# The last stage of a two-layer graph, attention and expert block, with each tile's chain spread over four turns

**Profiler page.** One profiled execution on the slowest core, in us unless ns is written; L12 is line 12 of the kernel. 1 busy time (PEld: TensorE's weight loads), 2 busy tenths in 40 slices (PEclk: granted clock), 3 DMA queues, 4 the chain that ended last, 5 costly groups with the idle time before them and its releaser, 6 DMA issues. The chain is left out here.

```text
span 4669.0 us, 65973 instructions
## 1 busy us (share of the span) xinstructions
PE 3492.9 (75%) x18715; PEld 2894.8 (62%) x18715; DVE 2822.6 (60%) x7961; ACT 1446.4 (31%) x3679; POOL 2519.9 (54%) x2788
## 2 busy tenths in 40 slices
PE   0396787787778767999368377777877777777777
PEld 0275666666666666888368366666666666666665
DVE  5454666566666553000665577777777777777775
ACT  0152111111111132333123344444444444444443
POOL 0004777777777602221530666666666676666662
PEclk9998999999999859999689677877778787777777
DMA  3103333333333314665334322222222222222221
GB/s 122 27 31 93 101 102 100 101 100 101 100 100 102 89 56 163 233 234 191 111 116 136 86 77 74 79 76 75 72 76 77 77 77 69 81 75 78 77 74 22
DMA packets 271845, 447.40 MB, mean 96 GB/s; under 512 B 50544, under 2 KB 193355, under 8 KB 271627
## 3 DMA queue, kind: packets, MB, share of 16 engines
q0 software_dynamic: 94752, 264.28, 20.4%
q1 hardware_dynamic: 176987, 181.84, 12.1%
HBM read 386.02 MB, written 66.36 MB: 97 GB/s over the span
## 5 line engine op out<-in xcount | busy, mean ns | idle before, releaser
L1785 POOL DMA_INDIRECT e_messages<-att_table,e_sources x882 | 866.5, 982 | 310.0 <-issue 264.9
L785 POOL DMA_INDIRECT b_messages<-sup_table,b_sources x882 | 854.7, 969 | 286.2 <-issue 225.7
L948 PE MATMUL b_agg<-b_messages,b_spread 128*128 128x256 f32 x1764 | 481.8, 442 | 191.6 <-DMA b_messages<-sup_table,b_sources 191.6
L948 PEld LDWEIGHTS b_agg<-b_messages,b_spread 128*128 128x128 f32 x1764 | 393.7, 226 | 279.7 <-issue 190.2
L2226 PE MATMUL e_aggps<-e_messages,e_spread 128*128 128x260 f32 x1764 | 474.0, 435 | 10.9 <-DVE e_messages L2030 10.9
L2226 PEld LDWEIGHTS e_aggps<-e_messages,e_spread 128*128 128x128 f32 x1764 | 383.6, 221 | 110.5 <-issue 27.9
L1768 POOL TENSOR_SCALAR e_rootin<-e_norm 128x1 f32<-128x1 f32 x147 | 220.1, 1497 | 309.8 <-ACT e_squares L1887 152.7
L1266 POOL DMA_INDIRECT d_rows<-xe_table,slot_token x112 | 105.9, 945 | 408.9 <-PE d_turn L1306 259.1
L845 DVE TENSOR_SCALAR b_spread<-node,e_dst,e_weight 128x128 f32<-128x128 f32 x882 | 235.7, 359 | 104.1 <-PE b_agg L948 74.7
L2029 DVE TENSOR_TENSOR e_messages<-e_messages,e_ex 128x2304 f32<-128x2304 f32 x98 | 250.3, 2554 | 50.0 <-ACT e_ex L1856 50.0
L1295 DVE TENSOR_TENSOR d_y<-d_down,d_w 128x512 f32<-128x512 f32 x56 | 38.8, 692 | 386.9 <-PE d_down L1327 386.9
(11 more groups left out here) (441 smaller groups left out, 7895.5 us busy)
## 6 DMA issues: line engine op xcount, KB each, us to landing
d_w<-L_ffn_down SPq DMA_DIRECT2D x56, 640.0 KB, 5.0
d_w<-L_ffn_up SPq DMA_DIRECT2D x56, 514.0 KB, 3.8
conv<-c_conv SPq DMA_DIRECT2D x49, 384.0 KB, 2.8
e_conv<-conv SPq DMA_DIRECT2D x49, 384.0 KB
y_table<-d_y SPq DMA_DIRECT2D x56, 256.0 KB, 2.2
b_messages<-sup_table,b_sources POOLq DMA_INDIRECT x882
e_messages<-att_table,e_sources POOLq DMA_INDIRECT x882
att_table<-c_table SPq DMA_DIRECT2D x49, 134.0 KB, 2.0
```

Source lines behind the costliest of these rows:

```text
L785: pool.indirect_dma_start(messages[:, b, j, :], None, g.sup_table[:, :], bass.IndirectOffsetOnAxis(ap=sources[:, b, j:j + 1], axis=0)).the ...
L948: last = pe.matmul(agg_ps[:, 0:D], spread[:, half, j % HALF, :], messages[:, b, j, :], start=j == 0, stop=j == STEPS - 1)
L1785: pool.indirect_dma_start(messages[:, b, j, :], None, g.att_table[:, :], bass.IndirectOffsetOnAxis(ap=sources[:, b, j:j + 1], axis=0)).the ...
```

**Old kernel.**

- median of 3 runs: 4665.18 us (4664.5 to 4670.34)
- the profiled execution: 4670.79 us, span 4669.0 us
- busy over the span: TensorE 75%, VectorE 60%, GpSimd 54%, ScalarE 31%
- last stage: from about 2625 us to the end
- 3500 to 4000 us, inside the last stage: TensorE 390.5, VectorE 373.5, GpSimd 339.6, ScalarE 225.3 us busy; granted clock 0.79; DMA share 0.28
- executions of one gather's line, whole stage: 882, 866.5 us busy

**Computes.**

```python
xn = _layernorm(x, axis=-1)
x = x + _L1_gnn_ref(xn, edge_index, ...) + _L1_mix_ref(xn[None], ...)[0]
x = x + _L1_ffn_ref(_layernorm(x, axis=-1)[None], ...)[0]
# _L1_gnn_ref: attention over edges, 4 heads of 64
alpha = leaky_relu(a_src[src] + a_dst[dst], 0.2)
ex = exp(alpha - segment_max(alpha, dst)[dst])
out = elu(segment_sum(xp[src] * (ex / segment_sum(ex, dst)[dst]), dst) + bias)
# _L1_mix_ref: convolution of 768 channels, batch norm, relu, length-bounded maps
out = v * relu(k).sum * relu(q) / (v + 1e-15)        # for each node and group, since L is 1
ft = bounded(out) @ w_res + b_res; fx = tanh(|ft|) * ft / |ft|
# _L1_ffn_ref: shared MLP 256-256-128-256, and 4 experts 256-128-64-256, the best 2 weighted by softmax
h = relu(x @ eW1 + eb1); h = relu(h @ eW2 + eb2); o = h @ eW3 + eb3
return shared + sum(sel(o) * topw)
```

**Modification.** The last stage is written anew, and unrolled in Python instead of a hardware loop.

- A part stands in its engine's order with a lag: `finish@2` in turn n works on tile n - 2. G and X of a tile run over turns 0 to 2, its experts in turn 3.
- GpSimd makes all four inverse roots of a turn (of four different tiles) in one set of operations on four columns, after the first 5 of the 18 gathers.
- Messages have three buffers, the rows of the node's own features four. The nodes' rows are kept in DRAM (`x2_table`, written in the stage before) and loaded again.
- The one-hot matrix is made in bf16 by VectorE and expanded to f32 by ScalarE, instead of the other way round.
- The expert weights multiply the hidden values of layer 2, ahead of the third layers, which then sum in PSUM with the shared MLP; the second layers give nodes on partitions and 64 columns each.

```diff
+EARLY = 5
+DVE_ORDER = ("build@0 exponents@1 finish@2 scan@0 norm@3 tangent@1 scale@1 last_of_run@0 gate_1@3 sum_up@2 gate_2@3 "
+             "node_max@0 gate_3@3 weigh@3 attend@0 outputs@3")
+ACT_ORDER = ("expand@1 rows@0 exps@1 st0@0 elu@2 xf_turned@3 st1@0 scale@0 square4@1 tanh@2 layer_1@3 st2@0 gates@3 picks@0 relu@-1 "
+             "ratios@3 layer_2@3 fetches@0 weights@3 hx_turned@3 square3@0 copies0@-1 mixed_turned@0 copies1@-1 square2@-1")
+PE_ORDER = ("scores@0 residual@1 turn_run@0 st0@0 turned@3 st1@0 layer_1@3 st2@0 pick@0 sums@1 layer_2@3 "
+            "lift0@-1 fetch@0 turn_weighed@3 outputs@3 turn_mixed@0 lift1@-1")
...
+                sp.wait_ge(s["added"], t + 1)
+                sp.dma_start(g.x2_table[t * P:(t + 1) * P, :], g.xn[:, t, :]).then_inc(s["x2_out"], 16)
...
+        messages = sb("e_messages", [P, 3, STEPS, TBL])
+        own = sb("e_own", [P, 4, TBL])
...
+        def turns(parts, order):
+
+            steps = [item.split("@") for item in order.split()]
+            for turn in range(-1, T + 4):
+                for name, late in steps:
+                    t = turn - int(late)
+                    if 0 <= t < T:
+                        parts[name](t)
...
+            def gather(t, steps):
+                if t >= 3:
+                    pool.wait_ge(s["agg_done"], t - 2)
+                for j in steps:
+                    pool.indirect_dma_start(messages[:, t % 3, j, :], None, g.att_table[:, :],
+                                            bass.IndirectOffsetOnAxis(ap=g.e_src[:, t * STEPS + j:t * STEPS + j + 1], axis=0)).then_inc(messages_in[t % 3], 16)
+
+            def roots(turn):
+
+                for ready, t in (("norm2_ready", turn), ("norm3_ready", turn - 1), ("norm4_ready", turn - 2), ("moments_ready", turn - 3)):
+                    if 0 <= t < T:
+                        pool.wait_ge(s[ready], t + 1)
+                b = turn % 2
+                pool.tensor_scalar(bounded[:, :], root_in[:, b, :], 1e-30, None, ALU.max)
+                pool.drain()
+                pool.tensor_tensor(root[:, b, :], bounded[:, :], exponent[:, :], ALU.pow)
+                pool.drain()
+                pool.tensor_scalar(cut[:, b, :], root[:, b, 0:2], ATANH_MAX, 1.0, ALU.mult, ALU.min)
+                pool.tensor_tensor(length4[:, b, :], bounded[:, 2:3], root[:, b, 2:3], ALU.mult)
+                pool.drain()
+                pool.sem_inc(s["roots_ready"], 1)
+            gather(0, range(STEPS))
+            for turn in range(T + 3):
+                if turn + 1 < T:
+                    gather(turn + 1, range(EARLY))
+                roots(turn)
+                if turn + 1 < T:
+                    gather(turn + 1, range(EARLY, STEPS))
...
-                act.copy(spread_h[:, :, :], spread[:, :, :]).then_inc(s["spreadh_ready"], 1)
+                act.copy(spread[:, :, :], spread_h[:, t % 2, :, :]).then_inc(s["expanded"], 1)
...
+                act.activation(divisor[:, :, :], cat[:, :, 64:96], ACT.Identity, bias=tiny[:, :]).then_inc(s["scaled_cat"], 1)
...
+            def tangent(t):
+                dve.wait_ge(s["res_done"], t + 1)
+                dve.wait_ge(s["roots_ready"], t + 2)
...
+            def norm(t):
+                dve.wait_ge(s["roots_ready"], t + 4)
...
+            def weigh(t):
+                dve.wait_ge(s["hidden2"], t + 1)
+                dve.tensor_tensor(hid_x2[:, :], f_ps[1][:, D:2 * D], x_b2[:, :], ALU.add)
+                dve.drain()
+                dve.scalar_tensor_tensor(heads(hid_x2[:, :]), heads(hid_x2[:, :]), 0.0, wide(weight[:, 0:4], 64), ALU.max, ALU.mult).then_inc(s["hx_ready"], 1)
...
-                    for e in range(4):
-                        dve.drain()
-                        dve.scalar_tensor_tensor(res, expert_ps(e), weight[:, e:e + 1], res, ALU.mult, ALU.add)
+                dve.tensor_tensor(result[:, t % 2, :], rows(t), f_ps[1][:, 0:D], ALU.add).then_inc(s["result_ready"], 1)
...
-                    for e in range(4):
-                        last = pe.matmul(expert_ps(e), hid_x2[:, e, :], x_w3[:, e, :], start=True, stop=True)
+                for c in range(2):
+                    last = pe.matmul(f_ps[1][:, 0:D], hid_x2t[:, c, :], x_w3[:, c, :], start=False, stop=c == 1)
```

More of the change, by code:

```diff
@@ L1387, in _ @@
                 step(t, t % 2)
+            sp.wait_ge(s["x2_out"], 16 * T)
             for done in (table_out, conv_out):
@@ L1559, in _ @@
                         norms(n)
+            dve.drain()
+            for c in range(6):
+                dve.bn_aggr(g.bn_mv[:, c, :], g.conv_stats[:, c, :, :].rearrange("p a n -> p (a n)"))
         @block.tensor
@@ L1636, in layer1_outputs @@
         w_dw, w_pw = sb("e_wdw", [P, 6]), sb("e_wpw", [P, 6, P])
         cat = sb("e_cat", [P, 16, 96])
[L1638 to L1641, removed]
+        squares = sb("e_squares", [P, 2 * CQ], BF16)
+        exponent, tiny = sb("e_exponent", [P, 4]), sb("e_tiny", [P, 1])
+        root_in, bounded, root = sb("e_rootin", [P, 2, 4]), sb("e_bounded", [P, 4]), sb("e_root", [P, 2, 4])
@@ L1672, in layer1_outputs @@
+        own_in = [sem("e_own_in" + str(b)) for b in range(4)]
+        x_loaded = [sem("e_x_in" + str(b)) for b in range(4)]
         conv_loaded = [sem("e_conv_in0"), sem("e_conv_in1")]
         result_out = [sem("e_result_out0"), sem("e_result_out1")]
-        LOADS = 16 * 28
+        LOADS = 16 * 24
         block = ctx.enter_context(nc.Block())
[L1677 to L1703, removed]
+        def uses(t, n):
+            return 16 * (t // n + 1)
@@ L1739, in refill @@
[L1739 to L1751, removed]
@@ L1809, in F @@
-            def F(t, b):
-                def root():
-                    pool.wait_ge(s["moments_ready"], t + 1)
-                    inverse_root(t, rs[:, :], root_in[0], mv[:, 1:2], EPS, ALU.add, "bounded_f", "rs_ready")
-                return {"root": root}
-            def G(t, b):
-                if isinstance(t, int) and t >= T - 1:
-                    return {}
-                return {"first": lambda: gather(t + 1, 1 - b, 0), "second": lambda: gather(t + 1, 1 - b, 1), "third": lambda: gather(t + 1, 1 - b, 2)}
@@ L1821, in _ @@
-            ORDER = "F.root X.scale_3 G.first X.length G.second Y.scale_1 G.third".split()
-            def turn(t, b, *on):
-                one_turn(ORDER, (G, X, F), t, b, on)
-            for part in range(3):
-                gather(0, 0, part)
-            turns(pool, turn)
+            def gather(t, steps):
[4 more added lines that the diff above has]
+                                            bass.IndirectOffsetOnAxis(ap=g.e_src[:, t * STEPS + j:t * STEPS + j + 1], axis=0)).then_inc(messages_in[t % 3], 16)
@@ new lines, in relu, with copies, part @@
+            def relu(t):
+                act.wait_ge(conv_loaded[t % 2], uses(t, 2))
+                for c in range(6):
+                    last = act.activation(conv_in[:, t % 2, c, :], conv_in[:, t % 2, c, :], ACT.Relu, bias=bn_b[:, c:c + 1], scale=bn_a[:, c:c + 1])
+                last.then_inc(s["h_in"], 1)
+            flat = cat[:, :, :].rearrange("p a n -> p (a n)")
+            def copies(r):
+                def part(t):
+                    act.wait_ge(s["mixed_ready"], t)
+                    act.wait_ge(s["m_done"], t * 2 + r + 1)
+                    act.copy(flat[:, r * 384:r * 384 + 384], m_ps[0][:, 0:384])
+                    act.copy(flat[:, CQ + r * 384:CQ + r * 384 + 384], m_ps[1][:, 0:384]).then_inc(s["m_copied"], 1)
+                return part
@@ new lines, in tanh, with xf_turned, layer_1 @@
+            def tanh(t):
+                act.wait_ge(s["roots_ready"], t + 3)
+                act.activation(tanh4[:, :], length4[:, t % 2, :], ACT.Tanh).then_inc(s["tanh_ready"], 1)
+            def xf_turned(t):
+                act.wait_ge(s["xf_turned"], t + 1)
+                act.copy(xf_t[:, :, :], f_ps[0][:, 0:D].rearrange("p (c n) -> p c n", c=2)).then_inc(s["xft_ready"], 1)
+            def layer_1(t):
+                act.wait_ge(s["hidden1"], t + 1)
+                for c in range(2):
+                    act.activation(hid_s[:, c, :], f_ps[1][:, D + c * P:D + (c + 1) * P], ACT.Relu, bias=s_b1[:, c:c + 1])
+                for e in range(4):
+                    last = act.activation(hid_x[:, e, :], f_ps[0][:, e * P:(e + 1) * P], ACT.Relu, bias=x_b1[:, e:e + 1])
+                last.then_inc(s["hidden1_ready"], 1)
@@ L1943, in _ @@
-            turns(act, turn)
+            turns({"expand": expand, "rows": rows_, "st0": spread_turned(0), "st1": spread_turned(1), "st2": spread_turned(2), "picks": picks, "fetches": fetches,
+                   "exps": exps, "elu": elu, "relu": relu, "copies0": copies(0), "copies1": copies(1), "square2": square2, "scale": scale, "square3": square3, "mixed_turned": mixed_turned,
+                   "square4": square4, "tanh": tanh, "xf_turned": xf_turned, "layer_1": layer_1, "gates": gates, "ratios": ratios,
```

(130 more changed lines are left out.)

738 lines of the change are left out of this document (269 added, 469 removed).

**Forecast.** VectorE was taken to limit the last stage's turn: 28.5 us work, 4 drains, 3 waits, 35.5 us. 4665 - 255 saved + 20 for filling, emptying and the last tile's chain = 4430 us; 4410 with the clock, range 4300 to 4530.

**Effect.** The edit saved 5.8% of the run time.

| | before | after |
|---|---|---|
| median | 4666.84 us (4664.5 to 4670.34, 4 runs) | 4393.81 us (4392.02 to 4396.29, 4 runs) |
| span of the profiled execution | 4669.0 us | 4390.6 us |
| first gather of the last stage | 2562.5 us | 2567.5 us |
| first, last start of the result's add | 2708.8, 4664.1 us | 2729.2, 4388.0 us |
| one turn, from these | 40.74 us | 34.56 us |

The ratio is 0.9415, with a 95% interval of 0.9398 to 0.9431: 273 us less, where 255 to be saved minus 20 to be paid, and 20 for the clock, had been forecast.

What follows compares the result with a forecast made beforehand.

Steps and rivals of the forecast that it cites:

- 255 to be saved: Last stage: 49 turns, each 5.2 us shorter, save 255 us.
- 20 to be paid: Last stage: two more turns to fill and empty the pipeline, and the last tile's longer chain, cost some 20 us.
- 20 for the clock: TensorE's granted clock, 0.79 before, may rise when it waits less: 4410 us said instead of 4430.
- Waits of 5.8 us a turn would mostly go, and 3 us come back: VectorE, last stage: splitting a tile's chain over four turns removes most waits; 3 us return behind TensorE's sums and the shared root.
- VectorE's work would fall by 2 us to 28.5 us a turn, and its drains take 4: VectorE, last stage: fewer updates and moved steps leave about 28.5 us of work and 4 us of drains, limiting the turn.
- TensorE would lose 3.4 us and get 2.4 us back: TensorE, each turn: the experts' 64-row matmuls go, 3.4 us; about 2.4 us of others come, with narrower second layers.
- A turn would fall from 40.7 to 35.5 us: Last stage: VectorE's work, drains and returning waits make a turn of 35.5 us, against one tile every 40.7 us before.
- Filling and emptying would cost 20 us: Last stage: two more turns and the last tile's longer chain cost some 20 us; earlier stages unchanged apart from 49 hidden stores.
- The step that failed: Last stage: VectorE, with 28.5 us of work and 4 us of drains, limits the new turn; 3 us of waits add.
- GpSimd's roots: GpSimd, each turn: three long roots, 1.5 us of bounding each, become one; eighteen gathers remain, near 24 us.
- The slower outcome: Shared root waits for four chains; one late chain stretches a turn to 43 us, the kernel to about 4800; slower 0.04.

**Why the prediction was right in its time, and what it had wrong about the limit.**

The prediction was 4410 us (4300 to 4530); the kernel took 4393.81 us, 0.9415 times the 4666.84 us of before. Three names of parts are used below: `norm` is VectorE's normalising of a tile for the experts, `attend` its last products of the mixer, `lift` TensorE's matmuls that make the mixer's tile. Point by point:

**The main cause.** Most of the gain comes from spreading a tile's edge attention over three turns, so that hand-offs between engines lie under other tiles' work. With the new kernel's edge attention alone put back into one turn it took 4598.6 us: 205 of the 273 us went. VectorE then waited 65.8 us in 13 turns for turned scores, which stood behind TensorE's 8.6 us sums; in the new kernel that wait is 22.0 us in 14. Only one order of the parts within that one turn was tried. The second cause is the expert weighting ahead of the third layers: alone on the kernel before it gave 4564.2 us, 99 us less. The parts do not add up: 205 and 99 are more than 273, and the new kernel with its edge attention in one turn, which still has the weighting, is 34 us slower than the kernel before with the weighting alone. The lags of the mixer and the experts, the single root, the third message buffer and the one-hot matrix in bf16 were not tried by themselves, so their share stays open.

**Waits of 5.8 us a turn would mostly go, and 3 us come back.** In sum that held: 5.75 us a turn before, 3.3 after. Two of the three places had been named, behind the shared root (1.1 us) and behind the experts' second layer (0.7 us). The largest had not: 1.6 us for the turned scores, which ScalarE copies only behind its 2.1 us expansion of the one-hot matrix.

**VectorE's work would fall by 2 us to 28.5 us a turn, and its drains take 4.** It is busy 399.9 of 500 us, 28.3 us of a turn of 35.4 us in the middle of the stage, and 3.8 us are left beside work and waits. Both held. (The 30.5 us that had been read for VectorE before, and the 31.9 us for TensorE, are 0.1 us too high.)

**TensorE would lose 3.4 us and get 2.4 us back.** The third layers and the turning of the weighted hidden values take 21.1 us in 14 turns, 1.5 us a turn. This term was not in the sum.

**A turn would fall from 40.7 to 35.5 us.** Over the stage it fell to 34.56 us, by 6.2 us and not by 5.2. The forecast took the mean of the whole stage for the turn before, with its shorter last turns, and added up a turn in the middle for the one after. By the starts of the result's add, a turn in the middle was 41.4 us before (36 turns, 2915.8 to 4404.8 us) and 35.5 us after (40 turns, 2906.2 to 4326.6 us). So the sum of the new turn was right, and the saving was set too small by this comparison; the 20 us taken off for the clock made up about half of the missing 41 us (296.5 - 255).

**Filling and emptying would cost 20 us, with the 49 new stores hidden.** The first result came 20.4 us later, and 2.3 us were won behind the last. The sum held, its parts less so: 5.0 of the 20.4 us lie ahead of the last stage's first gather, where the stages before had been said to stay as they are. What causes them was not tried.

**The step that failed: that VectorE's work with its drains sets the new turn, and its waits add to it.** What sets it is a loop. The mixer's tile has one buffer: when `attend` of one tile has read it, ScalarE squares that tile's result and copies the next tile in, in two pieces with TensorE's lift between, squares it, GpSimd makes the shared root, and only then does `norm` start on VectorE. The timelines show one round; first ScalarE, then GpSimd, then VectorE, each with start, us, what, and in brackets what it waited for:

```profile
3545.91 0.46 ACT L1834 COPY e_cat<-e_m 128x384 f32<-128x384 f32 x1
...
3549.15 0.48 ACT L1834 COPY e_cat<-e_m 128x384 f32<-128x384 f32 x1 [1.90 <-PE e_m L2174]
...
3550.09 1.48 ACT L1840 ACTIVATE e_squares<-e_cat 128x1536 bf16<-128x1536 f32 x1
```

```profile
3551.75 0.24 POOL L1771 TENSOR_SCALAR e_bounded<-e_rootin 128x4 f32<-128x4 f32 x1 [5.69 <-ACT e_squares L1840]
3553.63 1.04 POOL L1773 TENSOR_TENSOR e_root<-e_bounded,e_exponent 128x4 f32<-128x4 f32 x1 [1.63 <-issue]
3554.83 0.25 POOL L1775 TENSOR_SCALAR e_cut<-e_root 128x2 f32<-128x2 f32 x1 [0.16 <-issue]
```

```profile
3520.01 0.41 DVE L2033 TENSOR_SCALAR e_xf<-e_xrows,e_mv,e_root 128x256 f32<-128x256 f32 x1 [1.03 <-POOLq L1777]
...
3544.56 0.69 DVE L2047 TENSOR_TENSOR e_mixed<-e_mixed,e_divisor 128x512 f32<-128x512 f32 x1
...
3555.41 0.41 DVE L2033 TENSOR_SCALAR e_xf<-e_xrows,e_mv,e_root 128x256 f32<-128x256 f32 x1 [1.03 <-POOLq L1777]
```

From `norm` (3520.01) to the end of `attend` (3545.25) are 25.2 us on VectorE; from there to the next `norm` (3555.41) the loop through ScalarE, TensorE and GpSimd takes 10.2 us, with VectorE's other work in its shadow. Together they are the turn of 35.4 us. TensorE is on the first part too: VectorE scales the messages, TensorE sums them, and in all 14 turns VectorE then waits for the experts' second layer, 0.7 us on the average, which comes behind those sums:

```profile
3528.64 8.14 PE L2164 MATMUL e_aggps<-e_messages,e_spread 128*128 128x260 f32 x36
...
3537.05 1.00 PE L2224 MATMUL e_f<-e_xw,e_hidx 128*128 128x64 f32 x8
```

```profile
3538.09 0.42 DVE L2085 TENSOR_TENSOR e_hidx<-e_f,e_xb 128x256 f32<-128x256 f32 x1 [0.54 <-PE e_f L2224]
```

Four runs on the new kernel agree on the loop, and no engine's total explains them all:

- Moving the copy of the scores ahead of the expansion took VectorE's 1.6 us wait away; `norm`'s wait grew from 1.1 to 2.8 us, and the kernel took 4388.0 us, as before.
- 2.2 us of spare VectorE work a turn in the shadow, behind `attend`, cost 26 us (4419.5 us).
- The same work between `norm` and `attend` cost 102 us (4495.7 us), nearly all of 49 x 2.2.
- A second buffer for the mixer's tile, together with orders in which the copies and their square no longer stand behind ScalarE's square of `attend`'s result, cut the loop: 4280.2 us, 114 us less. The turn fell by 2.3 us, to 32.24 us over the stage, with VectorE busy 85%. Buffer and orders were not tried apart.

The Trainium skill, in "Perfetto Trace Analysis", section "Optimization Strategy", says that a gap which repeats on the engine that should be saturated can mean too few buffers for the next tile. This trace agrees: the same two waits, 1.6 and 1.1 us, stand in all 14 turns of the stretch, and with the second buffer and its orders the first is gone and the second stands in 2 turns of 15.

The forecast came out because the 3.3 us of waits that this loop leaves on VectorE were close to the 3 us that had been added. 1.8 us of them are at the two places that had been named, 1.6 us at one that had not: that the sum of waits fits is in part luck.

**The clock.** 20 us had been taken off for a higher granted clock. It rose a little, from 0.78 to 0.81, and a pass of the edge sums went from 430 to 385 ns. What that gave to the time was not separated. TensorE is busy 79% of the stretch; the sums and `lift` are on the loop, so some of it can have counted.

**GpSimd's roots.** Three long roots with 1.5 us of bounding each had been read, and would become one. The 1.5 us are a mean of very different ones: in one turn single boundings took 0.22 us, 1.63 us beside VectorE's building of the one-hot matrix, and 2.63 us beside its scaling of the messages (more below). In the new kernel bounding and `pow` of the one root take 0.3 and 1.0 us a turn. None of this was in the sum.

**The slower outcome.** A turn of 43 us, from the root that waits for four chains, did not come. The root is on the loop, but with one late chain of the four (the squares), and GpSimd waits 6 us a turn for it with the first gathers already issued. What separate roots would give was not tried.

**What to carry to other kernels.**

When in-order engines work on several tiles at once, look for the loop before adding up an engine's work and waits: a single buffer that is read late in one turn and refilled early in the next, with everything in between. Waits inside its shadow are worth little by themselves (a wait of 1.6 us a turn removed gave about 6 us of 4394), while a second buffer, with the orders that use it, gave 114 us. The same spare work put at two places of one engine's order, here 26 against 102 us, tells which stretch is on the loop. And compare a turn in the middle with a turn in the middle: the mean over a stage has its shorter last turns in it.

**What the runs showed of the hardware.**

The granted clock of TensorE differed between kernels whose arithmetic is nearly the same. Over long stretches inside the stage it was 0.73 with the edge attention in one turn (TensorE busy 71%), 0.77 with the expert weighting alone on the kernel before (79%), 0.78 in the kernel before (78%), 0.79 with the spare work between `norm` and `attend` (75%), 0.81 in the changed kernel (79%) and 0.85 with two buffers for the mixer's tile (80%). These are means between its two levels: in the changed kernel the rows show 1.00 (2.4 GHz) from 2450 to 2550 us, with TensorE busy throughout, and 0.50 (1.2 GHz) from 2580 to 2620 us, with TensorE busy for 10.5 of 40 us. The busy share does not put the kernels in order, and neither does TensorE's longest single wait: 6.2 us in the kernel at 0.73 and 5.9 us in the one at 0.79. No run changed the clock alone.

The instruction that issues a gather on GpSimd takes 0.95 us in most cases, and 2.0 and 2.3 us while VectorE scales the messages, a product of two tiles in SBUF that takes 2.6 us for each half. In the changed kernel, GpSimd and then VectorE:

```profile
3522.14 2.01 POOL L1762 DMA_INDIRECT e_messages<-att_table,e_src  x1 [0.31 <-issue]
3524.45 2.26 POOL L1762 DMA_INDIRECT e_messages<-att_table,e_src  x1 [0.30 <-issue]
3527.02 0.94 POOL L1762 DMA_INDIRECT e_messages<-att_table,e_src  x1 [0.30 <-issue]
```

```profile
3520.74 2.59 DVE L1990 TENSOR_TENSOR e_messages<-e_messages,e_ex 128x2304 f32<-128x2304 f32 x1
...
3523.35 2.54 DVE L1990 TENSOR_TENSOR e_messages<-e_messages,e_ex 128x2304 f32<-128x2304 f32 x1
```

So the mean depends on what falls beside the scaling: 1110 ns here, 1120 ns with the expert weighting alone and 1164 ns with two buffers for the mixer's tile, against 982 ns in the kernel before and 981 ns with the edge attention in one turn. It does not follow VectorE's load: 982 and 1120 ns stand beside the same 373 of 500 us busy. In the kernel before, the two operations of one root fell beside the scaling (3532.44 to 3537.56 us) and were long; those of the root at 3520.25 us, beside nothing of the kind, took 0.22 and 0.58 us:

```profile
3532.44 2.63 POOL L1768 TENSOR_SCALAR e_rootin<-e_norm 128x1 f32<-128x1 f32 x1 [3.01 <-ACT e_squares L1878]
3535.26 2.75 POOL L1771 TENSOR_TENSOR e_r<-e_rootin,e_exponent 128x1 f32<-128x1 f32 x1 [0.18 <-POOL e_rootin L1768]
```

`attend`'s products of two tiles in SBUF, 0.69 us each at 3543.02 to 3545.25 us, go with smaller steps:

```profile
3542.03 0.95 POOL L1762 DMA_INDIRECT e_messages<-att_table,e_src  x1 [0.30 <-issue]
3543.29 1.25 POOL L1762 DMA_INDIRECT e_messages<-att_table,e_src  x1 [0.30 <-issue]
3544.84 1.23 POOL L1762 DMA_INDIRECT e_messages<-att_table,e_src  x1 [0.30 <-issue]
```

The Trainium skill, in "GPSIMD Engine Reference", section "Specifications", says that GpSimd's interfaces to SBUF are shared with VectorE and contended by VectorE instructions with two SBUF inputs; by that rule, this trace agrees, with 1.0 to 1.3 us more for an issue beside the scaling and 0.3 us beside `attend`. Beside shorter VectorE updates of two SBUF inputs, 0.4 us each at 3528.66 and 3529.15 us, the issues stayed at 0.95 us. By GpSimd's 6 us of room a turn, it should have cost no time here; no run moved it alone.
